# Attention contexts as three fp16 passes over halved probabilities and values, one step later, with the softmax scale moved into the mask pass

## The chip, the cores and the metric

The kernel runs on one core of one Trainium2 chip. The metric is device time in microseconds (us), lower is better: the median of the runs of one program. The engines are PE (TensorE), DVE (VectorE), ACT (ScalarE), POOL (GpSimd) and SP (SyncE, which here only issues DMAs).

## What is computed

Two layers of graph attention with a residual, on 128 graphs of 128 nodes with 384 features in fp32, six heads of 64. The reference, cut down:

```python
def layer(h, Wq, bq, Wk, bk, Wv, bv, Wf, bf, mask):      # h is (128, 128, 384)
    q, k, v = heads(h @ Wq + bq), heads(h @ Wk + bk), heads(h @ Wv + bv)
    scores = einsum('bhqd,bhkd->bhqk', q, k) / sqrt(64)
    probs = softmax(scores + where(mask, 0, -9e15), axis=-1)
    ctx = einsum('bhqk,bhkd->bhqd', probs, v)
    return merge_heads(ctx) @ Wf + bf
for l in (0, 1):
    x = x + layer(relu(layernorm(x)), *weights[l], adj)
```

## The kernel before

Four graphs make a group, a group in one layer makes a unit, and there are 64 units; `A` and `B` are the last two. Slot `t` has four **steps** (i = 0 to 3), and in each step every engine works on several graphs at different stages, given as an offset from graph (t, i): the scores of graphs 0 and +1, softmax of -1, the transposition of the probabilities of -2, the projections of +4, and so on. `over_slots` runs slots 1 to 61; what stands ahead of it and the last units are written out by hand. All synchronisation is by semaphores, and each engine works through its own list in the order in which the code issues it. Nothing is reordered at run time, so an instruction that waits holds everything behind it on its engine.

**PE.** An even step (i = 0, 2) does the scores of two graphs, then the contexts of two graphs (`pair_at`), four pieces of the Q and K projections (`project_qk`), one value projection (`project_v`) and one output projection (`output`). An odd step has five pieces, a value projection and an output projection. All products but the contexts are already three fp16 passes over a high and a low half (`three`: hi*hi, hi*lo, lo*hi). The contexts (`apply_probs`) are fp32: six products per graph, each with a 128x64 stationary operand (the values of one head), where even heads write the lower 64 partitions of the bank and odd heads the upper 64.

**PSUM banks.** `ps_shared[0]` and `ps_shared[1]` are used in turn by contexts, value projections and output projections. So `project_v` waits until the context that stood in its bank has been read out. That reading is `ctx_hi` on ACT (`ct_hi`, the fp16 high half) and then `ctx_lo` on DVE (`ct_lo`, context minus high half, counted by `ct_set`).

**DVE** does per step: `probs_turn` (32x32 block transposition of the probabilities), `add_residual`, `h_turn`, `statistics`, `invert_sums`, `mask_and_max` (per head: scores plus mask, and the row maximum), in even steps two `ctx_lo`, and `qk_lo_out` for each finished chunk of Q or K.

**ACT** does `exp` (six heads), `ctx_hi`, `qk_hi_out`, `relu`, `h_hi`, `v_out` (the values from PSUM) and the mask. **POOL** does the small norm arithmetic, `add_out_bias`, `scale_probs`, `negate_max` (row maximum times the softmax scale, negated, as the bias of exp) and `h_lo`. **SP** moves the transposed blocks through DRAM and back (`keep_probs`, `bring_probs`, and the same for h), loads x and the adjacency and stores the output.

The lines that set PE's wait in an even step, where graph (t + 1, i) minus 7 is the second graph of the pair whose contexts the same step has just formed:

```python
cu, ci = graph_at(t, i, -7)
elif i % 2 == 0 and exists(cu):
    pe.wait_ge(ct_set, unit_count(cu, PER, ci + 1))
```

Of the kernel before, what the change touches and what calls it, by code (L numbers as in the profile page):

```python
# [21 lines left out]
def build(nc, x, adj, layers, out):  # L22
# [19 lines left out]
    X_BUFFERS = 7  # L42
    CONSTS = 4
# [13 lines left out]
    def exists(t):  # L57
        return 0 <= t <= LAST - 1
# [40 lines left out]
    def pair_at(t, i):  # L99

        return [] if i % 2 else [graph_at(t, i, -4), graph_at(t, i, -3)]


    A, B = LAST - 2, LAST - 1
    SPARE = [(GROUPS - AHEAD - 1 - k) % X_BUFFERS for k in range(2)]

# [4 lines left out]
    with ExitStack() as ctx:  # L111
# [10 lines left out]
        w_raw = [[sb(f"w{n}_raw{l}", [P, KT, H], F32) for n in NAMES] for l in range(LAYERS)]  # L122
# [24 lines left out]
        exp_scale = [sb(f"exp_scale{l}", [P, 1], F32) for l in range(LAYERS)]  # L147
# [28 lines left out]
        v = [sb(f"v{b}", [P, PER, H], F32) for b in range(2)]  # L176
        probs = [sb(f"probs{k}", [P, HEADS, NODES], F32) for k in range(2)]
        row_max = [sb(f"row_max{k}", [P, HEADS], F32) for k in range(2)]
        exp_bias = [sb(f"exp_bias{k}", [P, HEADS], F32) for k in range(2)]
# [49 lines left out]
        v_projected = sem("v_projected")  # L229
        v_set = sem("v_set")  # L230
# [5 lines left out]
        bias_ready = sem("bias_ready")  # L236
# [5 lines left out]
        p_back = [sem(f"p_back{i}") for i in range(PER)]  # L242
        ctx_summed = sem("ctx_summed")
# [56 lines left out]
        def _(sp):  # L300
# [41 lines left out]
            def bring_back(t, i, dram, moved, kept, back, taken):  # L342

                wait(sp, taken, unit_count(t, PER, i - 1))
# [8 lines left out]
            def bring_probs(t, i):  # L353
                bring_back(t, i, p_dram, p_moved, p_kept, p_back, ctx_summed)
# [5 lines left out]
            def bring_h(t, i):  # L360
                bring_back(t - 1, i, h_dram, h_moved, h_kept, h_back, ht_set)
# [7 lines left out]
            def slot(t):  # L369
                for i in range(PER):  # L370
                    pu, pi = graph_at(t, i, -2)
                    hu, hi = graph_at(t, i, 9)
                    su, si = graph_at(t, i, -5)
# [10 lines left out]
                    if exists(pu):  # L384
                        bring_probs(pu, pi)
                    if exists(hu):
                        bring_h(hu, hi)

            def last_units():
                keep_probs(A - 1, 2)  # L390
                store(A - 2, 3)
# [91 lines left out]
        def _(pool):  # L483
# [22 lines left out]
            def negate_max(t, i):  # L506

                wait(pool, exp_done, unit_count(t, PER, i - 1))
                wait(pool, masked, unit_count(t, PER, i + 1))
# [14 lines left out]

            def slot(t):
                for i in range(PER):
                    nu, ni = graph_at(t, i, 10)
                    hu, hi = graph_at(t, i, 8)
                    pu, pi = graph_at(t, i, -1)
                    if exists(nu):  # L530
                        norm(nu, ni)
# [4 lines left out]
                    if exists(t):  # L536
                        negate_max(t, i)
# [3 lines left out]
            def last_units():  # L541
# [3 lines left out]
                negate_max(A, 0)  # L545
                scale_probs(A - 1, 3)
                negate_max(A, 1)
                scale_probs(A, 0)
                negate_max(A, 2)
                scale_probs(A, 1)  # L550
                negate_max(A, 3)
# [3 lines left out]
                negate_max(B, 0)  # L555
                negate_max(B, 1)
                negate_max(B, 2)
                scale_probs(B, 0)
                negate_max(B, 3)
# [27 lines left out]
            negate_max(0, 0)  # L587
            negate_max(0, 1)
# [5 lines left out]
            negate_max(0, 2)  # L594
# [3 lines left out]
            negate_max(0, 3)  # L598
# [8 lines left out]
        def _(pe):  # L607
# [60 lines left out]
            def project_v(t, i):  # L668
# [4 lines left out]
                cu, ci = graph_at(t, i, -7)  # L673
                ou, oi = graph_at(t, i, -9)
# [11 lines left out]
                elif i % 2 and exists(ou):  # L686

                    pe.wait_ge(out_added, unit_count(ou, PER, oi + 1))
                else:
# [24 lines left out]
            def apply_probs(t, i):  # L714
                b = unit_no(t) % 2
# [725 lines left out]
```

## Time and profile before

| | |
|---|---|
| median of 3 runs (lowest to highest) | 1887.63 us (1887.12 to 1888.18) |
| span of the profiled execution | 1888.3 us |
| PE busy | 1863.7 us, 99% |
| ACT busy | 1525.4 us, 81% |
| DVE busy | 1474.6 us, 78% |
| POOL busy | 1182.2 us, 63% |
| granted PE clock, 118 to 1770 us | 1.00 |

The profile gives no other time of the profiled execution than its span, which is 0.7 us above the median. Busy times are unions of the recorded durations of an engine; two neighbours of one engine can overlap in the records, so the cost of an instruction in a row of instructions is the distance from its start to the next start, and that is called its spacing here. A duration is longer than the spacing by the part that overlaps the next.

### The profile page before, as it was taken

What the parts mean: (1) busy time and instruction counts of PE and PEld (TensorE: products, weight loads), DVE (VectorE), ACT (ScalarE), POOL (GpSimd) and SP (SyncE); (2) the same over time, 40 slices, a digit from 0 to 9 for tenths busy, and PEclk for the clock granted to TensorE, in tenths of its full rate; (3) what the DMA queues carried; (4) which work ended last, traced back from release to release, by engine and by line L of the source; (5) the groups of instructions that cost most, each with busy time, mean ns of one, the idle gap of its engine ahead of it and who ended that gap; (6) DMA issues with size and microseconds to landing.
All of it is one profiled execution on the core that took longest, in us unless ns stands there. A gap on an engine that the chain in (4) does not pass through costs nothing.

```text
span 1888.3 us, 51061 instructions
## 1 busy us (share of the span) xinstructions
PE 1863.7 (99%) x15794; PEld 1080.9 (57%) x15794; DVE 1474.6 (78%) x5319; ACT 1525.4 (81%) x4553; POOL 1182.2 (63%) x1797
## 2 busy tenths in 40 slices
PE   7999999999999999999999999999999999999998
PEld 3555555555555555555555555555555555555555
DVE  7887777778777777778777777777777877777776
ACT  5888888888888887888888888888888887888885
POOL 4766666666666666666666666666666666666652
PEclk8999999999999999999999999999999999999999
DMA  6565766666666666666667666666666666665655
GB/s 197 171 182 175 210 201 193 197 181 203 204 199 188 183 195 199 202 193 190 187 196 209 194 193 187 196 199 202 192 199 187 196 203 194 189 181 183 183 168 189
DMA packets 439928, 363.12 MB, mean 192 GB/s; under 512 B 207700, under 2 KB 406888, under 8 KB 439656
## 3 DMA queue, kind: packets, MB, share of 16 engines
q1 hardware_dynamic: 439656, 359.86, 62.8%
q8 instruction: 126, 2.06, 0.5%
q14 instruction: 146, 1.20, 0.2%
HBM read 184.30 MB, written 175.37 MB: 190 GB/s over the span
## 4 chain that ended last, share of the span: by engine, by line
PE 86%; DMA 5%; SPq 5%; DVE 2%; issue 1%; ACT 0%; POOL 0%; DVEq 0%; POOLq 0%; ACTq 0%
PE ps_qk L646 12%; PE ps_qk L647 12%; PE ps_qk L648 12%; PE ps_shared L646 12%; PE ps_shared L648 12%; PE ps_shared L647 12%; PE ps_shared L734 9%; PE ps_scores L754 6%; SPq L347 3%; DMA p_dram<-p_blocks 2%; DMA p_moved<-p_dram 2%; SPq L310 1%; DMA wk_raw<-in_L_gnn_Wk 0%; DVE h_blocks L1184 0%; DVE largest L1101 0%
## 5 line engine op out<-in xcount | busy, mean ns | idle before, releaser
L944 ACT ACTIVATE probs<-probs,exp_bias,exp_scale 128x128 f32<-128x128 f32 x1512 | 723.2, 483 | 1.2 <-POOL exp_bias L510 1.2
L515 POOL TENSOR_TENSOR probs<-probs,row_rcp 128x768 f32<-128x768 f32 x252 | 370.8, 1471 | 530.3 <-DVE row_rcp L1208 530.3
L1218 DVE SCALAR_TENSOR_TENSOR qk_lo<-ps_qk,qk_bias,qk_hi 128x512 f16<-128x512 f32 x384 | 285.9, 748 | 129.7 <-ACT qk_hi L927 127.0
L1238 DVE CUSTOM_DVE_ANT_0 probs<-ps_scores,mask 128x128 f32<-128x128 f32 x1512 | 340.1, 287 | 1.1 <-issue 0.6
L920 ACT ACTIVATE v<-ps_shared 128x384 f32<-128x384 f32 x252 | 124.0, 492 | 250.9 <-PE ps_shared L648 250.7
L1248 DVE SCALAR_TENSOR_TENSOR x_tile<-ps_shared,out_scale,x_tile 128x384 f32<-128x384 f32 x256 | 157.9, 617 | 208.2 <-PE ps_shared L648 207.0
L927 ACT ACTIVATE qk_hi<-ps_qk,qk_bias 128x512 f16<-128x512 f32 x384 | 258.9, 674 | 38.1 <-PE ps_qk L648 38.1
L944 ACT ACTIVATION_READ_ACCUMULATOR probs<-probs,exp_bias,exp_scale 128x1 f32 x1512 | 288.0, 190 | 0.0
L522 POOL TENSOR_TENSOR ht_lo<-h_moved,ht_hi 128x384 f16<-128x384 f32 x252 | 231.8, 920 | 44.5 <-ACT ht_hi L911 43.9
L504 POOL TENSOR_TENSOR x_tile<-x_tile,out_bias 128x384 f32<-128x384 f32 x256 | 257.6, 1007 | 1.1 <-DVE out_bias L1167 1.1
L646 PE MATMUL ps_shared<-wf_hi,ct_hi 128*128 128x384 f16 x768 | 250.4, 326 | 0.0
L647 PE MATMUL ps_shared<-wf_lo,ct_hi 128*128 128x384 f16 x768 | 250.4, 326 | 0.0
L648 PE MATMUL ps_shared<-wf_hi,ct_lo 128*128 128x384 f16 x768 | 250.4, 326 | 0.0
L1184 DVE STREAM_TRANSPOSE p_blocks<-probs 128x768 f32<-128x768 f32 x252 | 244.0, 968 | 5.3 <-POOL probs L515 5.1
L646 PE MATMUL ps_shared<-wv_hi,ht_hi 128*128 128x384 f16 x756 | 247.2, 327 | 0.0
L647 PE MATMUL ps_shared<-wv_lo,ht_hi 128*128 128x384 f16 x756 | 247.1, 327 | 0.0
L648 PE MATMUL ps_shared<-wv_hi,ht_lo 128*128 128x384 f16 x756 | 247.0, 327 | 0.0
L646 PE MATMUL ps_qk<-ht_hi,wq_hi 128*128 128x512 f16 x576 | 219.5, 381 | 0.0
L646 PE MATMUL ps_qk<-ht_hi,wk_hi 128*128 128x512 f16 x576 | 219.0, 380 | 0.0
L647 PE MATMUL ps_qk<-ht_lo,wq_hi 128*128 128x512 f16 x576 | 218.8, 380 | 0.0
L648 PE MATMUL ps_qk<-ht_hi,wq_lo 128*128 128x512 f16 x576 | 218.8, 380 | 0.0
L647 PE MATMUL ps_qk<-ht_lo,wk_hi 128*128 128x512 f16 x576 | 218.3, 379 | 0.0
(134 smaller groups left out, 3577.5 us busy)
## 6 DMA issues: line engine op xcount, KB each, us to landing
p_dram<-p_blocks SPq DMA_DIRECT2D x256, 384.0 KB, 2.4
p_moved<-p_dram SPq DMA_DIRECT2D x1024, 96.0 KB, 2.4
h_dram<-h_blocks SPq DMA_DIRECT2D x252, 192.0 KB, 2.3
h_moved<-h_dram SPq DMA_DIRECT2D x1008, 48.0 KB, 2.0
x_tile<-in_x SPq DMA_DIRECT2D x128, 192.0 KB, 2.9
out_x<-x_tile SPq DMA_DIRECT2D x128, 192.0 KB, 2.7
adj_u<-in_adj SPq DMA_DIRECT2D x64, 64.0 KB, 2.5
wv_raw<-in_L_gnn_Wv SPq DMA_DIRECT2D x2, 576.0 KB, 4.8
```

The costliest lines, as they stand in the source:

```text
L504: nc.gpsimd.tensor_tensor(xs, xs, out_bias[l][:, :], ALU.add).then_inc(res_ready, 1)
L515: nc.gpsimd.tensor_tensor(probs_of(t, i), probs_of(t, i), row_rcp[i % 2][:, :].rearrange("p (a o) -> p a o", o=1) .to_broadcast([P, HEADS, ...
L522: nc.gpsimd.tensor_tensor(in_order(ht_lo[b][:, :, rows]), moved_in_order(h_moved[i % 2]), in_order(ht_hi[b][:, :, rows]), ALU.subtract).th ...
L646: pe.matmul(acc, a_hi, b_hi, start=first, stop=False)
L647: pe.matmul(acc, a_hi, b_lo, start=False, stop=False)
L648: return pe.matmul(acc, a_lo, b_hi, start=False, stop=last)
L734: mm = pe.matmul(ctx_bank(i)[odd * DH:(odd + 1) * DH, c * P:(c + 1) * P], v[b][:, i, hd * DH:(hd + 1) * DH], turned[:, odd * PAIRS + c, :, :],
L927: nc.scalar.activation(qk_hi[b][:, chunk, :], ps_qk[chunk % QK_BANKS][:, :], ACT.Identity, bias=qk_bias[layer_of(t)][:, chunk // KT, chunk ...
L944: ins = nc.scalar.activation(tile[:, s, :], tile[:, s, :], ACT.Exp, bias=exp_bias[i % 2][:, s:s + 1], scale=exp_scale[layer_of(t)][:, :], ...
L1184: return nc.vector.transpose(out.rearrange("p b (c k) -> p b c k", c=cols), view.rearrange("p (c b r) -> p b c r", c=cols, b=QUADS))
L1218: nc.vector.scalar_tensor_tensor(out=qk_lo[b][:, chunk, :], in0=ps_qk[chunk % QK_BANKS][:, :], scalar=qk_bias[layer_of(t)][:, chunk // KT, ...
L1238: ins = nc.vector.tensor_tensor_reduce(tile[:, s, :], score_bank(i, s // PAIRS)[:, (s % PAIRS) * P:(s % PAIRS + 1) * P], mask[b][:, i, :], ...
```

## The change

1. **Contexts.** For units 2 to 60 (`halved`) ACT makes an fp16 high half of the returned probabilities (`p_hi`, 128x768) and POOL the low half (`p_lo`). The values are split as well: `v_out` writes the fp16 high half and a new `v_lo` on DVE the low half, from PSUM. `apply_probs` then runs three fp16 passes of six 128x64 products instead of one fp32 pass. The halves of the probabilities lie over the raw weights of layer 0, the halves of a value row over the fp32 row.
2. **One step later.** Contexts go from graphs (-4, -3) to (-5, -4) in an even step, outputs from -4 to -5, residuals from -5 to -6. Values are kept in ten slots. The banks of value projections swap with the contexts. In even steps DVE now does `add_residual` ahead of `probs_turn`.
3. **Scale in the mask pass.** `mask_and_min` multiplies the scores by `minus_scale` (a 128x1 tensor, the softmax scale negated), adds a mask of opposite sign and takes the minimum; exp then uses -1.0 as an immediate scale and the minimum as its bias. `negate_max` on POOL is gone.

The core of the diff (the second line of `pair_at`, and the last units, are shifted in the same manner; `mask_and_max` is renamed in all its calls):

```diff
-        return [] if i % 2 else [graph_at(t, i, -4), graph_at(t, i, -3)]
+        return [] if i % 2 else [graph_at(t, i, -5), graph_at(t, i, -4)]
...
+    def halved(t):
+        return HALVED <= t < A - 1
...
-            return ps_qk[i % 2] if t == B else ps_shared[1] if t == 1 else ps_shared[1 - i % 2]
+            return ps_qk[i % 2] if t == B else ps_shared[1 - i % 2] if t == 0 else ps_shared[1] if t == 1 else ps_shared[i % 2]
...
-                nc.gpsimd.tensor_scalar(exp_bias[i % 2][:, :], row_max[i % 2][:, :], exp_scale[layer_of(t)][:, :],
-                                        -1.0, ALU.mult, ALU.mult).then_inc(bias_ready, 1)
...
+            def p_lo(t, i):
+                pool.wait_ge(p_hi_set, halved_count(t, i))
+                nc.gpsimd.tensor_tensor(p_part(i, 1), p_moved[i % 2][:, :, :].rearrange("p a n -> p (a n)"), p_part(i, 0),
+                                        ALU.subtract).then_inc(p_set, 1)
...
-                cu, ci = graph_at(t, i, -7)
-                ou, oi = graph_at(t, i, -9)
+                cu, ci = graph_at(t, i, -8)
+                ou, oi = graph_at(t, i, -10)
...
+                if halved(t):
+                    pe.wait_ge(p_set, halved_count(t, i))
+                    terms = [(v_part(t, i, a), p_part(i, b)) for a, b in ((0, 0), (1, 0), (0, 1))]
...
                 for c in range(PAIRS):
...
+                    for k, (values, turned) in enumerate(terms):
+                        turned = turned.rearrange("p (a s k) -> p s a k", a=QUADS, s=HEADS)
+                        for odd in range(2):
+                            hd = 2 * c + odd
+                            mm = pe.matmul(ctx_bank(i)[odd * DH:(odd + 1) * DH, c * P:(c + 1) * P],
+                                           values[:, hd * DH:(hd + 1) * DH], turned[:, odd * PAIRS + c, :, :],
+                                           start=k == 0, stop=k == len(terms) - 1)
...
+            def p_hi(t, i):
...
+                act.wait_ge(p_back[i], unit_count(t, 16 * QUADS, 16 * QUADS))
+                act.wait_ge(ctx_summed, unit_count(t, PER, i - 1))
+                nc.scalar.activation(p_part(i, 0), p_moved[i % 2][:, :, :].rearrange("p a n -> p (a n)"), ACT.Copy
+                                     ).then_inc(p_hi_set, 1)
...
-                                               bias=exp_bias[i % 2][:, s:s + 1], scale=exp_scale[layer_of(t)][:, :],
+                                               bias=row_min[i % 2][:, s:s + 1], scale=-1.0,
...
+            def v_lo(t, i):
+                dve.wait_ge(v_hi_set, halved_count(t, i))
+                nc.vector.tensor_tensor(v_part(t, i, 1), v_bank(t, i)[:, 0:H], v_part(t, i, 0), ALU.subtract
+                                        ).then_inc(v_set, 1)
...
-                        mask[b][:, i, :], 1.0, -3.0e38, ALU.add, ALU.max, row_max[i % 2][:, s:s + 1])
+                        mask[b][:, i, :], minus_scale[layer_of(t)][:, :], 3.0e38, ALU.add, ALU.min,
+                        row_min[i % 2][:, s:s + 1])
...
+                    if i % 2 == 0 and exists(ou):
+                        add_residual(ou, oi)
                     if exists(pu):
                         probs_turn(pu, pi)
-                    if exists(ou):
+                    if i % 2 and exists(ou):
                         add_residual(ou, oi)
+                    if i % 2 and halved(vu):
+                        v_lo(vu, vi)
...
+                    if i % 2 and halved(t + 1):
+                        v_lo(t + 1, i)
```

**DVE across the start of an even step.** Before, from the last two `qk_lo_out` of the odd step to the two `ctx_lo` of the even one (p_blocks is `probs_turn`, x_tile `add_residual`, row_rcp `invert_sums`, the cut rows are the other heads of the mask pass):

```order
L1218 SCALAR_TENSOR_TENSOR qk_lo<-ps_qk,qk_bias,qk_hi 128x512 x2
L1184 STREAM_TRANSPOSE p_blocks<-probs 128x768
L1248 SCALAR_TENSOR_TENSOR x_tile<-ps_shared,out_scale,x_tile 128x384
L1184 STREAM_TRANSPOSE h_blocks<-h 128x384
L1179 BN_STATS stats<-x_tile 128x6
L1181 BN_AGGR mean_var<-stats 128x2
L1208 RECIPROCAL row_rcp<-row_sum 128x6
L1238 ISA probs,row_max<-ps_scores,mask 128x128
...
L1212 TENSOR_TENSOR ct_lo<-ps_shared,ct_hi 128x384 x2
L1218 SCALAR_TENSOR_TENSOR qk_lo<-ps_qk,qk_bias,qk_hi 128x512
```

And now, at the same place:

```order
L1269 SCALAR_TENSOR_TENSOR qk_lo<-ps_qk,qk_bias,qk_hi 128x512 x2
L1258 TENSOR_TENSOR v<-ps_shared,v 128x384
L1300 SCALAR_TENSOR_TENSOR x_tile<-ps_shared,out_scale,x_tile 128x384
L1230 STREAM_TRANSPOSE p_blocks<-probs 128x768
L1230 STREAM_TRANSPOSE h_blocks<-h 128x384
L1225 BN_STATS stats<-x_tile 128x6
L1227 BN_AGGR mean_var<-stats 128x2
L1254 RECIPROCAL row_rcp<-row_sum 128x6
L1289 ISA probs,row_min<-ps_scores,mask,minus_scale 128x128
...
L1263 TENSOR_TENSOR ct_lo<-ps_shared,ct_hi 128x384 x2
```

A `v_lo` has come in ahead of the residual, and the transposition of the probabilities, which stood ahead of the residual, stands behind it, between the residual and `ctx_lo`. The mask pass reads one operand more.

**PE in an even step.** Before, with the first row of each run of products and what it waits for (cut rows are further products of the same run):

```order
L754 MATMUL ps_scores2<-qk_hi0 128x128 [waits masked]
...
L734 MATMUL ps_shared0<-p_moved0,v1 64x128 [waits p_back0,v_set]
L734 MATMUL ps_shared0<-p_moved0,v1 64x128 x5
L734 MATMUL ps_shared1<-p_moved1,v1 64x128 [waits p_back1,v_set,out_added]
L734 MATMUL ps_shared1<-p_moved1,v1 64x128 x5
L646 MATMUL ps_qk0<-ht_hi1,wq_hi0 128x512 [waits qk_set,ht_set]
...
L646 MATMUL ps_qk1<-ht_hi1,wq_hi0 128x512 [waits qk_set]
...
L646 MATMUL ps_shared1<-wv_hi0,ht_hi1 128x384 [waits ct_set,ht_set]
...
L646 MATMUL ps_shared0<-wf_hi0,ct_hi0 128x384 [waits ct_set]
```

And now, at the same place:

```order
L779 MATMUL ps_scores2<-qk_hi0 128x128 [waits masked]
...
L759 MATMUL ps_shared1<-p_half1,v 64x128 [waits p_set,v_set]
L759 MATMUL ps_shared1<-p_half1,v 64x128 x17
L759 MATMUL ps_shared0<-p_half0,v 64x128 [waits p_set,v_set,out_added]
L759 MATMUL ps_shared0<-p_half0,v 64x128 x17
L665 MATMUL ps_qk0<-ht_hi1,wq_hi0 128x512 [waits qk_set,ht_set]
...
L665 MATMUL ps_qk1<-ht_hi1,wq_hi0 128x512 [waits qk_set]
...
L665 MATMUL ps_shared0<-wv_hi0,ht_hi1 128x384 [waits ct_set,ht_set]
...
L665 MATMUL ps_shared1<-wf_hi1,ct_hi1 128x384 [waits ct_set]
```

The contexts have 18 products per graph instead of 6 and wait for the halves. The order of the runs is the same, and the value projection still goes to the bank of the second context and waits for its `ct_set`; the bank numbers have swapped.

## Rows read from the trace of the kernel before

**Rows 1.** The page: busy time, then shares of the ending chain.

```profile
PE 1863.7 (99%) x15794; PEld 1080.9 (57%) x15794; DVE 1474.6 (78%) x5319; ACT 1525.4 (81%) x4553; POOL 1182.2 (63%) x1797
...
PE 86%; DMA 5%; SPq 5%; DVE 2%; issue 1%; ACT 0%; POOL 0%; DVEq 0%; POOLq 0%; ACTq 0%
```

**Rows 2.** Busy times in the steady stretch (start:end, length, each engine, PEclk).

```profile
118.00:1770.00 1652.00, 1647.72 (x14065) 959.52 (x14064) 1292.71 (x4694) 1355.78 (x4067) 1054.30 (x1604) 1.00 0.64 194
```

**Rows 3.** Waits in 118:1770 (total us, times, longest).

```profile
PE ps_shared L734 <- DMA p_moved<-p_dram: 4.0, 8, 0.8
DVE x_tile L1248 <- PE ps_shared L648: 191.9, 228, 1.6
DVE qk_lo L1218 <- ACT qk_hi L927: 120.4, 115, 1.7
```

**Rows 4.** Timeline of PE (start us, duration us), a pair of steps.

```profile
906.69 0.23 PE L754 MATMUL ps_scores<-qk_hi 64*128 64x128 f16 x2
...
907.79 1.53 PE L734 MATMUL ps_shared<-p_moved,v 128*64 128x128 f32 x24
909.26 0.39 PE L646 MATMUL ps_qk<-ht_hi,wq_hi 128*128 128x512 f16 x1
...
911.86 0.33 PE L646 MATMUL ps_shared<-wv_hi,ht_hi 128*128 128x384 f16 x1
...
921.04 0.23 PE L754 MATMUL ps_scores<-qk_hi 64*128 64x128 f16 x2
```

**Rows 5.** Timeline of DVE in the even step that starts there.

```profile
905.44 0.97 DVE L1184 STREAM_TRANSPOSE p_blocks<-probs 128x768 f32<-128x768 f32 x1
906.86 0.62 DVE L1248 SCALAR_TENSOR_TENSOR x_tile<-ps_shared,out_scale,x_tile 128x384 f32<-128x384 f32 x1 [0.45 <-PE ps_shared L648]
907.40 0.57 DVE L1184 STREAM_TRANSPOSE h_blocks<-h 128x384 f32<-128x384 f32 x1
...
908.78 0.19 DVE L1208 RECIPROCAL row_rcp<-row_sum 128x6 f32<-128x6 f32 x1 [0.15 <-ACT probs L944]
908.93 0.29 DVE L1238 CUSTOM_DVE_ANT_0 probs<-ps_scores,mask 128x128 f32<-128x128 f32 x1
...
910.20 1.02 DVE L1212 TENSOR_TENSOR ct_lo<-ps_shared,ct_hi 128x384 f16<-128x384 f32 x2
```

**Rows 6.** Timeline of DVE in the set-up.

```profile
24.49 0.14 DVE L1153 TENSOR_SCALAR mask_shift<-exp_inverse 128x1 f32<-128x1 f32 x1
24.55 0.35 DVE L1155 TENSOR_SCALAR qk_bias<-bias_raw,b_scale 128x3 f32<-128x3 f32 x2
24.81 0.67 DVE L1091 TENSOR_SCALAR x_tile<-ones,bias_raw 128x128 f32<-128x128 f32 x3
...
55.95 0.98 DVE L1184 STREAM_TRANSPOSE p_blocks<-probs 128x768 f32<-128x768 f32 x1 [0.80 <-POOL probs L515]
56.85 0.13 DVE L1134 TENSOR_SCALAR bound<-largest_all 128x3 f32<-128x3 f32 x1
```

**Rows 7.** Groups by line and shape: four kinds of weight load.

```profile
L734 PEld LDWEIGHTS ps_shared<-p_moved,v 128*64 128x64 f32 x3072 | 166.2, 137 | 26.8 <-issue 10.9 <-DVE x_tile L1248 2.1 <-ACT v L920 0.8
...
L754 PEld LDWEIGHTS ps_scores<-qk_lo,qk_hi 64*128 64x128 f16 x1536 | 75.1, 94 | 0.0
...
L642 PEld LDWEIGHTS ps_shared<-wf_raw,x_tile 128*128 128x128 f32 x6 | 1.1, 190 | 0.7
...
L658 PEld LDWEIGHTS ps_qk<-ident,h 128*128 128x128 f32 x6 | 0.7, 140 | 1.6 <-ACT h L897 1.6
```

**Rows 8.** Timeline of ACT in an odd step.

```profile
918.00 0.52 ACT L911 ACTIVATE ht_hi<-h_moved 128x384 f16<-128x384 f32 x1
```

**Rows 9.** Groups by line and shape: three of POOL.

```profile
L515 POOL TENSOR_TENSOR probs<-probs,row_rcp 128x768 f32<-128x768 f32 x252 | 370.8, 1471 | 530.3 <-DVE row_rcp L1208 530.3
...
L504 POOL TENSOR_TENSOR x_tile<-x_tile,out_bias 128x384 f32<-128x384 f32 x256 | 257.6, 1007 | 1.1 <-DVE out_bias L1167 1.1
...
L510 POOL TENSOR_SCALAR exp_bias<-row_max,exp_scale 128x6 f32<-128x6 f32 x256 | 76.0, 297 | 21.6 <-DVE row_max L1238 16.9 <-ACT x_tile L944 3.8 <-issue 0.6
```

More of the change, by code:

```diff
@@ L42, in build @@
     X_BUFFERS = 7
+    V_SLOTS = 10
     CONSTS = 4
@@ L121, in build @@
         NAMES = ("q", "k", "v", "f")
-        w_raw = [[sb(f"w{n}_raw{l}", [P, KT, H], F32) for n in NAMES] for l in range(LAYERS)]
+        p_half = [sb(f"p_half{k}", [P, KT, 2 * H], F16) for k in range(2)]
+        w_raw = [[sb(f"w{n}_raw{l}", [P, KT, H], F32)[:, :, :] if l or j >= 2 else p_half[j][:, :, :].bitcast(F32)
+                  for j, n in enumerate(NAMES)] for l in range(LAYERS)]
         w_hi = [[sb(f"w{n}_hi{l}", [P, KT, H], F16) for n in NAMES] for l in range(LAYERS)]
@@ L146, in build @@
         both = sb("both", [P, 2], F32)
-        exp_scale = [sb(f"exp_scale{l}", [P, 1], F32) for l in range(LAYERS)]
+        minus_scale = [sb(f"minus_scale{l}", [P, 1], F32) for l in range(LAYERS)]
         out_scale = [sb(f"out_scale{l}", [P, 1], F32) for l in range(LAYERS)]
@@ L242, in build @@
         p_back = [sem(f"p_back{i}") for i in range(PER)]
+        p_hi_set = sem("p_hi_set")
+        p_set = sem("p_set")
         ctx_summed = sem("ctx_summed")
@@ L340, in keep_blocks, with bring_back @@
                              ).then_inc(kept[i], 16)
[L342 to L344 removed]
+            def bring_back(t, i, dram, moved, kept, back):
                 wait(sp, kept[i], unit_count(t, 16, 16))
@@ L353, in bring_probs @@
             def bring_probs(t, i):
-                bring_back(t, i, p_dram, p_moved, p_kept, p_back, ctx_summed)
+                du, di = graph_at(t, i, -2)
+                if halved(du):
+                    sp.wait_ge(p_set, halved_count(du, di))
+                else:
+                    wait(sp, ctx_summed, unit_count(t, PER, i - 1))
+                bring_back(t, i, p_dram, p_moved, p_kept, p_back)
             def keep_h(t, i):
@@ L383, in slot @@
                         load_x(t + 4, i)
-                    if exists(pu):
+                    late = i % 2 and pu < HALVED
+                    if exists(pu) and not late:
                         bring_probs(pu, pi)
@@ L387, in slot @@
                         bring_h(hu, hi)
+                    if exists(pu) and late:
+                        bring_probs(pu, pi)
             def last_units():
                 keep_probs(A - 1, 2)
+                store(A - 2, 2)
                 store(A - 2, 3)
@@ L535, in slot @@
                         scale_probs(pu, pi)
-                    if exists(t):
-                        negate_max(t, i)
+                    if halved(lu):
+                        p_lo(lu, li)
                     if exists(hu):
@@ L714, in apply_probs @@
             def apply_probs(t, i):
-                b = unit_no(t) % 2
-                vu, vi = graph_at(t, i, 7)
-                if t == 0 and i < 2:
-                    pe.wait_ge(v_set, unit_count(1, PER, PER))
+                vu, vi = graph_at(t, i, 8)
+                if i % 2 and vu < B:
+                    pe.wait_ge(v_set, unit_count(vu, PER, vi + 1))
+                else:
+                    wait(pe, out_added, unit_count(t, PER, i - 1))
+                    pe.wait_ge(v_set, unit_count(t, PER, i + 1))
@@ L790, in last_units @@
                 score(A, 0)
+                apply_probs(A - 2, 3)
                 project_qk(B, 0)
                 score(A, 1)
+                project_qk(B, 1)
+                project_qk(B, 2)
+                output(A - 2, 3)
                 score(A, 2)
-                for piece in range(1, 6):
+                for piece in range(3, 6):
                     project_qk(B, piece)
@@ L968, in slot @@
                             ctx_hi(cu, ci)
+                    lu, li = graph_at(t, i, -3)
+                    if halved(lu):
+                        p_hi(lu, li)
                     if exists(t + 1):
```

129 lines of the change are left out of this document (64 added, 65 removed).

## The prediction

> **What bounds the kernel now.** The page comes first: PE is busy 99% of the span, and 86% of the chain that ended last is PE's [rows 1]. The busy times of the steady stretch from 118 to 1770 us say the same: 1647.7 of 1652 us, at a granted clock of 1.00, with ACT at 1355.8 (82%), DVE at 1292.7 (78%) and POOL at 1054.3 (64%) [rows 2]. The waits of that stretch show the other side: PE waits 4.0 us in all, while DVE waits 191.9 us for PE's output projections and 120.4 us for ACT's qk_hi [rows 3]. So PE's own list is the bound, and shorter contexts would shorten the kernel, as long as nobody is later than PE.
>
> The timeline of PE gives the pattern, which repeats every two steps [rows 4]. I count from S, the first score of an even step (906.69). Contexts start at S+1.10 (907.79), the Q/K pieces at S+2.57 (909.26), the value projection at S+5.17 (911.86), and the next even step at S+14.35 (921.04). From the value projection to the next S is 9.18 us. The contexts of two graphs take 1.47 us, the scores ahead of them (36 fp16 products of 128 columns, in pairs on two halves of the array) 1.10 us.
>
> DVE in the same step [rows 5]: it transposes the probabilities at 905.44, ahead of the even step. The residual starts at S+0.17, released by the end of PE's output projection, and then come h_turn, statistics, invert_sums, six heads of the mask pass from 908.93, and two ct_lo from 910.20, which end at 911.22, S+4.53. The value projection needs the second of them. **Its slack is 0.64 us**, and it is the tightest of PE's waits that the change touches.
>
> **The change part by part.**
>
> *Contexts on PE.* 36 fp16 products take the place of 12 fp32 products (24 records). Both run as pairs, even and odd heads on different columns. The nearest row for 36 fp16 products of 128 columns in pairs is the scores' run, 1.10 us [rows 4]. That is 0.37 us less per pair of steps. The bounds are 1.10 below and 2.11 above (the load rival, below). I take 1.10, so PE alone would reach the value projection at S+4.80. 59 units are halved, that is 118 pairs of steps: 118 x 0.37 = 44 us, if nobody else is late.
>
> *DVE's chain to ct_lo.* This is where I expect the end of the wait to move. Three things change in it.
> 1. The residual is still released by PE at S+0.17. The new v_lo ahead of it costs no more than a ct_lo (1.02 for two [rows 5], so 0.51; same columns, same source) and falls into the place that the transposition leaves: 905.44 to 906.86 is 1.42 us, of which ACT's p_hi may take up to 1.0 by making the last qk_hi later. I cost it at nothing; if the cover is gone it adds up to 0.1 to 0.5.
> 2. The transposition of the probabilities now stands behind the residual. Its spacing is 56.85 - 55.95 = 0.90 us [rows 6]. In the place where it stood it was hidden by the wait for PE; here nothing hides it.
> 3. The mask pass reads its scale as a 128x1 tensor instead of an immediate. The trace has no such pass, but it has small DVE operations of both kinds: a start to the next start is 0.06 us with immediates (24.49 to 24.55) and 0.13 us with one 128x1 tensor (two in 24.55 to 24.81) [rows 6]. Bounds: nothing, and 0.07 us a head. As the resolution of these starts is 0.01, I take 0.065, six times 0.39 us per graph.
>
> The chain from the residual to the end of ct_lo was 4.36 us, with 0.15 idle before invert_sums [rows 5]. With the transposition ahead of it invert_sums comes later than ACT's last exp, so that idle time goes: 4.36 - 0.15 + 0.90 + 0.39 = 5.50. ct_lo ends at S+5.67; with 0.03 for the signal (no row shows it, 0 to 0.1) the value projection starts at S+5.70 instead of S+5.17. **PE then stands 0.90 us in every even step, ahead of the value projection, and the pair of steps is 0.53 us longer than before.** Behind the waiting project_v stand the output projection and all of the odd step, so the 9.18 us to the next S move as a block, and the residual that begins the next chain moves with them: nothing is caught up. There are 61 slots of this form with two even steps each, 122 x 0.53 = 65 us. The order of DVE holds in slot 1 too, where contexts are fp32; there it is only the wait that is shorter.
>
> *ACT.* p_hi copies 768 columns where h_hi copies 384 in 0.52 us [rows 8], so 1.04 at most, 236 times, 245 us. With 1355.8 that is 1601 in a stretch that grows to some 1712: 94% at the upper bound, under PE. It delays qk_hi in each step and with it qk_lo, whose slack to the next scores is covered by DVE's wait for qk_hi, 1.05 us in the mean of 115 [rows 3]. Cost nothing.
>
> *POOL.* p_lo lies between scale_probs, also 768 columns (1.47 us), and twice add_out_bias (2 x 1.01) [rows 9]; I take 1.8. 236 x 1.8 = 425 us come in, about 70 us of negate_max (0.30 each) go: 1054.3 + 425 - 70 = 1409 of 1712, 82%. Its result is needed a step later. POOL waits 530 us for invert_sums [rows 9], over 2 us each time, and p_lo falls into that wait. Cost nothing; it would take 2.5 us a piece to change this.
>
> *SP.* It issues the same DMAs. bring_probs now waits for p_lo of two graphs before instead of the contexts, which are later; the keep of the even step is issued up to 2 us later, because the transposition is, and its p_hi comes in the next step behind exp. Hidden by the extra step. *DVE in all*: 1292.7 + 230 x 0.51 + 230 x 0.39 = 1500 of 1712, 88%.
>
> *First and last units*: fp32 as before, the same PE work one step later, a POOL link less. Within 2 us, taken as 0.
>
> **Sum.** 1888.3 + 65 = 1953 for a profiled execution; its span is 0.7 above the median of the runs, so 1952.
>
> **A rule against the trace.** A product needs its weights. An fp32 load of 128x64 is recorded at 137 ns, of 128x128 at 190 ns, so 64 columns cost 53 ns over a base of 84; but the load for a transposition, 128 columns in one pass, is 140 ns, 56 over that base, so 28 for 64 columns [rows 7]. At 28 two loads just fit beside a pair of products. The Trainium skill ("TensorE: Matmul & The Clock Gate", sections on LDWEIGHTS and on Fast Weight Load) says that a load takes its columns divided by 1.2, in ns, and that the fast load is on only for 128 columns that are not fp32. By that rule a head's load is 53 ns, and the sum would be that of the first rival.
>
> **The rivals.**
> - *Weight loads bound the contexts.* If an fp16 load of 64 columns costs the 53 ns that fp32 shows [rows 7], 36 loads are 1.92 us, plus the 0.19 that the fp32 run has over its 24 x 53 ns: 2.11 us. The value projection would come at 1.10 + 2.11 + 2.60 = S+5.81, later than DVE's chain allows: +0.64 in 118 pairs, +0.53 in four, 1966. For it: the fp32 run fits 24 x 53 ns just as well as paired products. Against it: the 56 ns of the one-pass load.
> - *The 128x1 scale costs nothing*, being read while the pass before it drains. Then the chain is 5.11, the value projection at S+5.31, +0.14 x 122 = 17 us: 1905.
> - *PE keeps the lead, faster.* If ct_lo were done by S+4.80, the 44 us would come out whole: 1888.3 - 44 = 1844. Place: the same wait of project_v. It needs a chain of 4.60 us from the residual. It decides at 4.97: above that the pair is longer than before. For it: DVE is idle 22% of the stretch; against it: that idle time lies ahead of the residual and of qk_lo, not in this chain.
> - *The terms cancel*, chain at 4.97: no change, 1888.
>
> **How the numbers follow.** The forecast 0.45, loads 0.20, no cost of the scale 0.20, PE in the lead 0.09, cancelling 0.06. Faster and slower begin at 0.2%, about what a measurement of this kernel can tell from no change: 0.09 faster, 0.06 same, 0.85 slower. The range leaves out the last two: from under 1905 (an error of 0.05 in the chain is 6 us) to 6 above 1966, which is 1899 to 1972. The forecast's own range is 1938 to 1962.
>
> **What the profile would show.** The context run of two graphs at 1.1 us (2.1 if loads bind). A wait of PE in ps_shared for DVE's ct_lo, 0.9 us in the mean, about 120 times, 110 us in all; DVE's wait for the output projection still there. Spacing of a head in the mask pass 0.275 us, against (910.20 - 908.93) / 6 = 0.21 now [rows 5]. I am wrong if PE shows no wait for ct_lo, if the mask pass keeps its spacing, or if PE waits for p_set or v_set instead.

## The result, and the profile after

The changed kernel takes 1950.1 us in the median (1948.7 to 1951.6, four runs), the kernel before 1887.9 beside it. The ratio is 1.033, with a 95% interval of 1.0316 to 1.0342: slower, and 2 us from the forecast. The profiled execution has a span of 1946.9 us.

The page of the changed kernel, busy time and shares of the ending chain; it answers to [rows 1].

```profile
PE 1838.3 (94%) x17210; PEld 1040.0 (53%) x17210; DVE 1640.3 (84%) x5555; ACT 1549.7 (80%) x4789; POOL 1485.0 (76%) x1777
...
PE 56%; DVE 33%; issue 7%; POOL 1%; DMA 1%; SPq 1%; ACT 1%; DVEq 0%; POOLq 0%; ACTq 0%
```

PE fell from 99% to 94% busy, and a third of the chain has gone over to DVE. The steady stretch, now 118 to 1830 us, and its waits on three queues (total us, times, longest) answer to [rows 2, 3].

```profile
118.00:1830.00 1712.00, 1633.21 (x15551) 927.52 (x15546) 1453.66 (x4949) 1395.93 (x4320) 1360.38 (x1613) 1.00 0.63 188
```

```profile
DVE x_tile L1300 <- PE ps_shared L667: 209.6, 220, 1.8
PEld ps_shared L665 <- issue: 129.0, 114, 1.9
PE ps_shared L665 <- DVE ct_lo L1263: 76.7, 115, 1.4
...
DVE qk_lo L1269 <- ACT qk_hi L969: 33.5, 61, 4.9
```

One wait is new: PE stands for DVE's `ct_lo` 115 times, ahead of the value projection, and so does the weight load in front of it. The granted clock is 1.00 in both stretches, so the clock has no part in it. DVE still waits 209.6 us for PE over both kinds of step, in spite of being the one that is late: in an even step DVE first waits for PE's output projection, and then PE waits for DVE's `ct_lo`.

PE's timeline of one pair of steps (start us, duration us, operation), as in [rows 4]:

```profile
906.77 0.23 PE L779 MATMUL ps_scores<-qk_hi 64*128 64x128 f16 x2
...
907.88 1.20 PE L759 MATMUL ps_shared<-p_half,v 128*64 128x128 f16 x36
909.01 0.39 PE L665 MATMUL ps_qk<-ht_hi,wq_hi 128*128 128x512 f16 x1
...
911.39 0.38 PE L667 MATMUL ps_qk<-ht_hi,wq_lo 128*128 128x512 f16 x1
912.43 0.32 PE L665 MATMUL ps_shared<-wv_hi,ht_hi 128*128 128x384 f16 x1 [0.66 <-DVE ct_lo L1263]
...
921.61 0.23 PE L779 MATMUL ps_scores<-qk_hi 64*128 64x128 f16 x2
```

S is 906.77. Contexts start at S+1.11, the Q/K pieces at S+2.24, so the contexts' run is 1.13 us, against 1.47. The value projection starts at S+5.66, against 5.17, and the next even step 9.18 us after that, as before: the pair takes 14.84 us, against 14.35. Pieces of 512 columns start 0.22 us apart, so without a wait the value projection would have started at 911.61, S+4.84. PE stands 0.82 us. The record says 0.66 because the piece's own record (0.38) runs on past the 0.22; sums over this wait come out too small by that much each.

DVE's timeline of the same step answers to [rows 5].

```profile
906.00 0.55 DVE L1258 TENSOR_TENSOR v<-ps_shared,v 128x384 f16<-128x384 f32 x1
906.94 0.62 DVE L1300 SCALAR_TENSOR_TENSOR x_tile<-ps_shared,out_scale,x_tile 128x384 f32<-128x384 f32 x1 [0.39 <-PE ps_shared L667]
907.48 0.97 DVE L1230 STREAM_TRANSPOSE p_blocks<-probs 128x768 f32<-128x768 f32 x1
908.37 0.54 DVE L1230 STREAM_TRANSPOSE h_blocks<-h 128x384 f32<-128x384 f32 x1
...
909.48 0.17 DVE L1254 RECIPROCAL row_rcp<-row_sum 128x6 f32<-128x6 f32 x1
909.63 0.35 DVE L1289 CUSTOM_DVE_ANT_0 probs<-ps_scores,mask,minus_scale 128x128 f32<-128x128 f32 x1
...
911.27 1.02 DVE L1263 TENSOR_TENSOR ct_lo<-ps_shared,ct_hi 128x384 f16<-128x384 f32 x2
```

From the residual's start to the end of the second `ct_lo` it is 912.29 - 906.94 = 5.35 us, against 4.36. The residual still starts at S+0.17, the transposition of the probabilities behind it takes 0.89 to the next start, and a head of the mask pass (911.27 - 909.63) / 6 = 0.273 us, against 0.21.

61 slots with two pairs each, 122 x 0.49 = 60 us, where the spans differ by 1946.9 - 1888.3 = 58.6. The two numbers are near each other, but the difference isn't made up of 122 equal pieces. Here is where PE starts the scores of some graphs, counted from 0 over both layers:

| scores start at (us) | before | after | behind by |
|---|---|---|---|
| graph 4, the first step of slot 1 | 67.2 | 68.8 | 1.6 |
| graph 16, six pairs later | 157.4 | 165.1 | 7.8 |
| graph 244, 114 pairs later | 1801.4 | 1857.1 | 55.7 |
| end of the span | 1888.3 | 1946.9 | 58.6 |

Six pairs at 0.48 would be 2.9 us behind, so the start-up adds 4.9 us, and behind graph 244 another 2.9 us come in. The 114 pairs between them lose 47.9 us, which is 0.42 each. The reason is in the kernel before: 15 of its context runs in the steady stretch are longer than the usual 1.46 us, by 7.4 us in all (the recorded waits for the DMA of the probabilities, 4.0 us [rows 3], are a part of it), and in the changed kernel, whose contexts come a step later, that excess is 0.6 us. It is 0.6 too in the kernel below with `ct_lo` first, where PE has the lead, so it isn't PE's new wait that hides it.

The groups of the added and changed operations (count, busy us, mean ns):

```profile
L986 ACT ACTIVATE probs<-probs,row_min 128x128 f32<-128x128 f32 x1512 | 582.8, 390 | 2.5 <-DVE row_min L1289 2.5
L1289 DVE CUSTOM_DVE_ANT_0 probs<-ps_scores,mask,minus_scale 128x128 f32<-128x128 f32 x1512 | 430.9, 348 | 1.7 <-issue 1.2
L552 POOL TENSOR_TENSOR p_half<-p_moved,p_half 128x768 f16<-128x768 f32 x236 | 387.4, 1642 | 2.0 <-ACT p_half L961 2.0
...
L961 ACT ACTIVATE p_half<-p_moved 128x768 f16<-128x768 f32 x236 | 196.5, 833 | 4.4 <-DMA p_moved<-p_dram 3.3 <-issue 1.0
...
L759 PEld LDWEIGHTS ps_shared<-p_half,v 128*64 128x64 f16 x4248 | 122.2, 110 | 13.1 <-DVE v L1258 0.9
```

### The profile page after: what moved, and what is told of

It reads as the page before. It is cut to its first block, busy times and chain, and to the rows that moved or that the text cites. A ratio compares the mean times of both kernels' runs of the same rounds, so it can differ in the third digit from the quotient of the medians.

```text
span 1946.9 us, 54319 instructions
## 1 busy us (share of the span) xinstructions
PE 1838.3 (94%) x17210; PEld 1040.0 (53%) x17210; DVE 1640.3 (84%) x5555; ACT 1549.7 (80%) x4789; POOL 1485.0 (76%) x1777
## 3 DMA queue, kind: packets, MB, share of 16 engines
q8 instruction: 137, 2.24, 0.5%
## 4 chain that ended last, share of the span: by engine, by line
PE 56%; DVE 33%; issue 7%; POOL 1%; DMA 1%; SPq 1%; ACT 1%; DVEq 0%; POOLq 0%; ACTq 0%
PE ps_shared L665 13%; PE ps_shared L667 12%; PE ps_shared L666 12%; DVE probs L1289 11%; PE ps_qk L665 6%; PE ps_qk L667 6%; PE ps_qk L666 6%; DVE p_blocks L1230 6%; DVE ct_lo L1263 6%; DVE h_blocks L1230 3%; DVE stats L1225 3%; DVE qk_lo L1269 1%; DVE x_tile L1300 1%; SPq L367 1%; DMA p_dram<-p_blocks 1%
## 5 line engine op out<-in xcount | busy, mean ns | idle before, releaser
L986 ACT ACTIVATE probs<-probs,row_min 128x128 f32<-128x128 f32 x1512 | 582.8, 390 | 2.5 <-DVE row_min L1289 2.5
L1289 DVE CUSTOM_DVE_ANT_0 probs<-ps_scores,mask,minus_scale 128x128 f32<-128x128 f32 x1512 | 430.9, 348 | 1.7 <-issue 1.2
L552 POOL TENSOR_TENSOR p_half<-p_moved,p_half 128x768 f16<-128x768 f32 x236 | 387.4, 1642 | 2.0 <-ACT p_half L961 2.0
L948 ACT ACTIVATE v<-ps_shared 128x384 f16<-128x384 f32 x236 | 115.6, 490 | 262.2 <-PE ps_shared L667 262.2
L1269 DVE SCALAR_TENSOR_TENSOR qk_lo<-ps_qk,qk_bias,qk_hi 128x512 f16<-128x512 f32 x384 | 276.0, 745 | 39.8 <-ACT qk_hi L969 39.5
L986 ACT ACTIVATION_READ_ACCUMULATOR probs<-probs,row_min 128x1 f32 x1512 | 287.0, 190 | 0.0
```

The lines of the kernel that those rows point to most:

```text
L552: nc.gpsimd.tensor_tensor(p_part(i, 1), p_moved[i % 2][:, :, :].rearrange("p a n -> p (a n)"), p_part(i, 0), ALU.subtract).then_inc(p_set, 1)
L986: ins = nc.scalar.activation(tile[:, s, :], tile[:, s, :], ACT.Exp, bias=row_min[i % 2][:, s:s + 1], scale=-1.0, accum_out=row_sum[i % 2][ ...
L1269: nc.vector.scalar_tensor_tensor(out=qk_lo[b][:, chunk, :], in0=ps_qk[chunk % QK_BANKS][:, :], scalar=qk_bias[layer_of(t)][:, chunk // KT, ...
L1289: ins = nc.vector.tensor_tensor_reduce(tile[:, s, :], score_bank(i, s // PAIRS)[:, (s % PAIRS) * P:(s % PAIRS + 1) * P], mask[b][:, i, :], ...
```

## The experiments

Each kernel was timed beside the kernel before on the same chip. "V" is where the value projection of an even step starts, counted from S; it and the pair are medians of the steady stretch. The kernel before took 1885.1 to 1888.9 us in these comparisons, so a difference between two rows is good to a few us.

| run | median us | ratio to before, 95% | pair us | V |
|---|---|---|---|---|
| the change | 1950.1 | 1.0316 to 1.0342 | 14.84 | 5.66 |
| turn ahead | 1897.3 | 1.0030 to 1.0060 | 14.35 | 5.17 |
| immediate | 1905.9 | 1.0076 to 1.0106 | 14.48 | 5.30 |
| both | 1860.2 | 0.9834 to 0.9864 | 14.02 | 4.84 |
| ct_lo first | 1855.9 | 0.9810 to 0.9839 | 14.02 | 4.84 |
| one pass | 1950.6 | 1.0325 to 1.0355 | 14.84 | 5.66 |
| before, with scale | 1891.4 | 1.0019 to 1.0037 | 14.36 | 5.17 |
| before, turn behind | 1899.5 | 1.0058 to 1.0083 | 14.48 | 5.30 |
| qk_hi first | 1855.4 | 0.9824 to 0.9851 | 14.02 | 4.84 |

**The transposition back ahead of the residual** in the even steps, all else as in the change.

```
-                    if i % 2 == 0 and exists(ou):
-                        add_residual(ou, oi)
                     if exists(pu):
                         probs_turn(pu, pi)
-                    if i % 2 and exists(ou):
+                    if exists(ou):
                         add_residual(ou, oi)
```

> The changed kernel (1950 us, 14.84 us per pair of steps) with the transposition of the probabilities put back ahead of the residual in even steps. Theory D (the chain of DVE from the residual to ct_lo ends PE's wait): the transposition then fills the 0.4 us that DVE waits for PE and only the rest stands ahead of the residual, which starts at about S+0.59 instead of S+0.17; the chain behind it loses 0.89. The value projection comes at about S+5.2 instead of S+5.66: 0.47 less in 122 pairs, about 57 us, 1893. Rival L (the fp16 contexts and their weight loads make PE itself longer): no change, 1950. Rival H (the halves of probabilities or values come late): no change or slower.

1897.3 us: 53 less than the change, for an edit of order alone. DVE's timeline of an even step with S = 1214.79:

```profile
1214.02 0.55 DVE L1258 TENSOR_TENSOR v<-ps_shared,v 128x384 f16<-128x384 f32 x1
1214.48 0.97 DVE L1230 STREAM_TRANSPOSE p_blocks<-probs 128x768 f32<-128x768 f32 x1
1215.38 0.57 DVE L1300 SCALAR_TENSOR_TENSOR x_tile<-ps_shared,out_scale,x_tile 128x384 f32<-128x384 f32 x1
...
1218.77 1.02 DVE L1263 TENSOR_TENSOR ct_lo<-ps_shared,ct_hi 128x384 f16<-128x384 f32 x2
```

`ct_lo` ends at S+5.00, 0.52 earlier, not 0.89. Ahead of the residual the transposition is only partly covered: v_lo stands there now too, and the residual starts at S+0.59 with no wait at all. PE's wait for `ct_lo` is still there, but small (118 to 1770 us; total us, times, longest):

```profile
PE ps_shared L665 <- DVE ct_lo L1263: 16.0, 66, 0.6
```

**The mask pass with an immediate.** The scale is -1.0 instead of the 128x1 tensor; the softmax scale is left out of the computation.

```
-                        mask[b][:, i, :], minus_scale[layer_of(t)][:, :], 3.0e38, ALU.add, ALU.min,
+                        mask[b][:, i, :], -1.0, 3.0e38, ALU.add, ALU.min,
```

> The changed kernel with an immediate, -1.0, in place of the 128x1 scale of the mask pass; the softmax scale is thereby left out, so only the time counts. Theory D with a cost of the scale of 0.06 us a head: the chain is 0.37 shorter, 122 times, 45 us: 1905. D without such a cost: 1950. Rivals L and H: 1950.

1905.9 us, 44 less than the change. The mask pass, and PE's wait from 118 to 1770 us:

```profile
L1289 DVE CUSTOM_DVE_ANT_0 probs<-ps_scores,mask 128x128 f32<-128x128 f32 x1512 | 340.1, 287 | 1.9 <-issue 1.6
```

```profile
PE ps_shared L665 <- DVE ct_lo L1263: 35.1, 113, 1.0
```

One operand kind is worth 348 - 287 = 61 ns an operation, six times 0.37 us a graph, and V moves by 0.36. The rival of a free scale falls.

**Both edits together**, again without the softmax scale.

> Both edits together: transposition ahead of the residual, and an immediate in the mask pass (the softmax scale is left out). Theory D: the chain would let the value projection start at about S+4.8, where PE's own work ends too, so PE is the bound again and the pair is near 14.0 us: 1845 to 1850. Rival L: at least 1950. If the two edits simply added, 1848 as well, so the wait of PE for ct_lo is what to look at: it should be nearly gone.

1860.2 us, 1.5% less than before. PE's wait for `ct_lo` is gone from the stretch from 118 to 1770 us but for five times:

```profile
PE ps_shared L665 <- DVE ct_lo L1263: 0.9, 5, 0.2
```

The pair is 14.02 us, 0.33 less than before, which is what the contexts gave (1.47 - 1.13). 53 + 44 = 97 us for the edits apart, 90 for both. PE's own list stops the gain at V = S+4.84, where the two gains added would give 5.66 - 0.49 - 0.36 = S+4.81; that is 3 or 4 of the 7 us, and the rest is within the intervals of the ratios. The time is 10 us above what was expected; the experiment on ct_lo, next, bears on that.

**ct_lo ahead of the mask pass.** The whole computation of the change, with one call moved on DVE.

```
+                    for cu, ci in pair_at(t, i):
+                        if exists(cu):
+                            ctx_lo(cu, ci)
                     if exists(t):
                         mask_and_min(t, i)
-                    for cu, ci in pair_at(t, i):
-                        if exists(cu):
-                            ctx_lo(cu, ci)
```

> The changed kernel, complete, with the two ct_lo of an even step put ahead of the mask pass on DVE. Theory D: ACT has the second ct_hi ready at about S+2.9, when DVE is there too, so ct_lo ends at about S+3.9, under the S+4.84 where PE's own pieces end. No wait of PE is left in even steps, the pair is 14.0 us, and the 44 us of shorter contexts come out: 1845 to 1850, faster than both kernels. Rival L: 1950 or little less. A new wait could be that of exp for the mask pass, which is 1 us later, but it has over 2 us.

1855.9 us, 1.7% faster than before and 4.8% than the change. Its page, and DVE's and PE's timelines of an even step with S = 866.40:

```profile
PE 1823.4 (98%) x17210; PEld 1051.9 (57%) x17210; DVE 1629.2 (88%) x5555; ACT 1554.6 (84%) x4789; POOL 1486.3 (80%) x1777
...
PE 85%; DVE 4%; DMA 4%; SPq 3%; issue 2%; POOL 1%; ACT 1%; POOLq 0%; DVEq 0%; ACTq 0%
```

```profile
866.57 0.62 DVE L1300 SCALAR_TENSOR_TENSOR x_tile<-ps_shared,out_scale,x_tile 128x384 f32<-128x384 f32 x1
867.11 0.97 DVE L1230 STREAM_TRANSPOSE p_blocks<-probs 128x768 f32<-128x768 f32 x1
...
869.19 0.98 DVE L1263 TENSOR_TENSOR ct_lo<-ps_shared,ct_hi 128x384 f16<-128x384 f32 x2
870.09 0.34 DVE L1289 CUSTOM_DVE_ANT_0 probs<-ps_scores,mask,minus_scale 128x128 f32<-128x128 f32 x1
```

```profile
866.40 0.23 PE L779 MATMUL ps_scores<-qk_hi 64*128 64x128 f16 x2
...
871.23 0.33 PE L665 MATMUL ps_shared<-wv_hi,ht_hi 128*128 128x384 f16 x1
...
880.42 0.23 PE L779 MATMUL ps_scores<-qk_hi 64*128 64x128 f16 x2
```

DVE does the same work in the same number of instructions, with the transposition behind the residual and the dear mask pass, but `ct_lo` ends at S+3.77 and PE has the chain again. The mask pass starts at S+3.69, 0.83 us later than in the change (S+2.86), and no wait of PE shows it. That settles that the loss lay in the order of DVE's queue ahead of one wait and not in DVE's load: DVE is 88% busy here and 84% in the slower kernel.

The time is 6 to 11 us above the 1845 to 1850 us that were expected. The steady pairs are at 14.02, but the first ones are longer; PE's waits between 68 and 165 us are these:

```profile
PE ps_scores L779 <- DVE qk_lo L1269: 5.0, 2, 2.7
PE ps_qk L665 <- DVE qk_lo L1269: 2.1, 2, 1.1
PE ps_shared L759 <- DVE v L1258: 2.1, 2, 1.4
```

That is 9.2 us; before, the waits there were 0.8, and one of 2.0 at 67.2 us, which answers to the first of these (2.4 at 70.4). 6.7 of the 9.2 us end by 103.3 us, while DVE is splitting the second layer's weights (until 101.9) or has just done it. The other 2.5 come later, and no run shows what causes them.

**One pass.** Of the three passes of the halved contexts two are left out, the changed kernel otherwise.

```
-                    terms = [(v_part(t, i, a), p_part(i, b)) for a, b in ((0, 0), (1, 0), (0, 1))]
+                    terms = [(v_part(t, i, a), p_part(i, b)) for a, b in ((0, 0),)]
```

> The changed kernel with only the first of the three passes of the halved contexts (high by high; the two others are left out, so only the time counts). It takes some 0.75 us of PE work out of every pair of steps. Theory D: PE only waits longer for ct_lo, which is not moved, so 1950 within 4 us. Rival L, and any theory in which PE's products set the time: 118 x 0.75, 88 us faster, 1862.

1950.6 us: two thirds of the contexts' products are worth nothing. PE's timeline, S = 907.52:

```profile
907.52 0.23 PE L779 MATMUL ps_scores<-qk_hi 64*128 64x128 f16 x2
...
908.63 0.53 PE L759 MATMUL ps_shared<-p_half,v 128*64 128x128 f16 x12
909.09 0.39 PE L665 MATMUL ps_qk<-ht_hi,wq_hi 128*128 128x512 f16 x1
...
913.18 0.32 PE L665 MATMUL ps_shared<-wv_hi,ht_hi 128*128 128x384 f16 x1 [1.33 <-DVE ct_lo L1263]
```

The run falls from 1.13 to 0.46 us, the recorded wait behind it grows from 0.66 to 1.33, and V stays at S+5.66. 24 products less make 0.67 us, 0.028 each.

**The kernel before with the scale in the mask pass**: `negate_max` out of POOL, the 128x1 scale in the mask pass, exp with -1.0 and the row's least value as bias.

```
-                        mask[b][:, i, :], 1.0, -3.0e38, ALU.add, ALU.max, row_max[i % 2][:, s:s + 1])
+                        mask[b][:, i, :], minus_scale[layer_of(t)][:, :], 3.0e38, ALU.add, ALU.min,
+                        row_max[i % 2][:, s:s + 1])
...
-                                               bias=exp_bias[i % 2][:, s:s + 1], scale=exp_scale[layer_of(t)][:, :],
+                                               bias=row_max[i % 2][:, s:s + 1], scale=-1.0,
...
```

> The kernel before with the third part of the change alone: softmax scale as a 128x1 tensor in the mask pass, exp with an immediate scale, no negate_max on POOL. Theory D: six times 0.06 us more in the chain, ct_lo ends at about S+4.8 to 4.9, still ahead of the value projection at S+5.17 (S+5.05 if the signal takes 0.1), so no change, 1888 within 4 us. So the scale costs time only together with the transposition. A theory in which DVE's total load counts: 122 x 2 x 0.37 us, up to 90 us slower.

1891.4 us, 1.0028 [1.0019, 1.0037] of before, from 11 runs. The steady pairs are unchanged, 14.36 us, though the mask pass is at 348 ns as in the change. DVE's timeline of an even step with S = 908.79:

```profile
909.99 0.52 DVE L1156 BATCH_NORM_STATS2 stats<-x_tile 128x6 f32<-128x384 f32 x1
910.54 0.18 DVE L1158 BATCH_NORM_AGGREGATE mean_var<-stats 128x2 f32<-128x6 f32 x1
910.64 0.17 DVE L1185 RECIPROCAL row_rcp<-row_sum 128x6 f32<-128x6 f32 x1
...
912.42 1.01 DVE L1189 TENSOR_TENSOR ct_lo<-ps_shared,ct_hi 128x384 f16<-128x384 f32 x2
```

`ct_lo` ends at S+4.64, only 0.11 later than before and not 0.37 (0.13 in the median of the steady steps). From the statistics' start to the reciprocal's it is 0.65 us, against 0.89 before [rows 5]: the idle time ahead of `invert_sums` is gone here too, without the transposition. It was a wait for ACT's exp [rows 5], which is shorter in this kernel (see the part on the prediction). So most of the 0.37 us of a graph was paid for by this idle time, and the rest fits into the slack. The small loss is outside the steady pairs. In the profiled execution slot 1 starts at 70.2 us against 67.2, at graph 16 the kernel is 2.3 us behind, at the last scores 0.1, and the other 2.5 of its 2.6 us come behind them. The causes are open.

**The kernel before with the transposition behind the residual** in the even steps.

```
+                    if i % 2 == 0 and exists(ou):
+                        add_residual(ou, oi)
                     if exists(pu):
                         probs_turn(pu, pi)
-                    if exists(ou):
+                    if i % 2 and exists(ou):
                         add_residual(ou, oi)
```

> The kernel before with one edit: in even steps DVE does the residual ahead of the transposition. Theory D: ct_lo ended at S+4.53 with 0.24 us of it slack behind the statistics; now 4.53 - 0.24 + 0.89 = S+5.18, with 0.14 for the signal S+5.32 for the value projection instead of S+5.17: 0.15 x 122, 18 us slower, 1906. Rivals L and H, which need the new contexts: no change, 1888.

1899.5 us, 0.7% slower. DVE's timeline with S = 1217.00:

```profile
1217.18 0.62 DVE L1248 SCALAR_TENSOR_TENSOR x_tile<-ps_shared,out_scale,x_tile 128x384 f32<-128x384 f32 x1 [1.35 <-PE ps_shared L648]
...
1221.11 1.02 DVE L1212 TENSOR_TENSOR ct_lo<-ps_shared,ct_hi 128x384 f16<-128x384 f32 x2
```

`ct_lo` ends at S+5.13 and V comes at S+5.27 to 5.30: 0.13 us a pair, 16 us by 122 of them, 14 measured. The move costs 0.6 us of chain (4.53 to 5.13). Between the end of `ct_lo` and the first product there are 0.14 us here, so of the 0.64 us that were called slack only 0.50 could be used, and they take all but 0.1 of the 0.6.

**qk_hi ahead of h_hi on ACT**, on top of ct_lo first, in the even steps.

```
+                    if exists(t + 1) and i % 2 == 0:
+                        for chunk in chunks_done(i, 1):
+                            qk_hi_out(t + 1, chunk)
                     if exists(hu):
                         h_hi(hu, hi)
```

> The kernel with ct_lo ahead of the mask pass (1856 us, pair 14.02 us, which is PE's own work) and, in ACT's even steps, qk_hi ahead of h_hi, so that qk_hi no longer waits for the DMA that brings h back (0.4 to 0.8 us in even steps). Theory D says that PE is the bound there, so only the few pairs over 14.02 can shrink: 1856 or up to 3 us less. If ACT's wait for h were still part of what PE waits for, it would be 10 us or more.

1855.4 us, an interval that overlaps that of ct_lo first. ACT's wait for h, over the whole run, with ct_lo first and then here:

```profile
ACT ht_hi L940 <- DMA h_moved<-h_dram: 25.2, 35, 2.1
```

```profile
ACT ht_hi L940 <- DMA h_moved<-h_dram: 2.8, 5, 1.2
```

22 of 25 us of this wait were removed and no time came of it: ACT, 84% busy, was not what PE's next work waited for at that place.

## Why the prediction was right

**The mechanism is shown** from both sides. Each of the two additions to DVE's chain, taken out alone, gives back 53 and 44 us; both out, or `ct_lo` merely ahead of the mask pass, put PE in the lead and the kernel below before. Put alone into the kernel before, the scale leaves the pairs as they are and the transposition costs 14 us. So neither addition is the cause alone. The 0.64 us that were read from [rows 4, 5] hold two different things, and the runs tell them apart: 0.14 us from the end of `ct_lo` to the product, and 0.50 us of true slack. Ahead of `invert_sums` there are another 0.24 us of idle time in the chain. Alone, the scale lengthens the chain by 0.37 - 0.24 = 0.13 us and fits; the transposition by 0.89 - 0.27 = 0.62 (the 0.24, and 0.03 by which `h_turn` behind it is shorter), 0.12 too much; together, as the 0.24 can be used only once, by 0.37 + 0.89 - 0.27 = 0.99, 0.49 too much. Those are the 0, 0.12 and 0.48 us by which the pairs grew in the three kernels.

**The contexts** took 1.13 us for two graphs, where 1.10 was taken from the scores' run; PE alone reaches the value projection at S+4.84, not 4.80. Then 0.34 us a pair is what the halving frees, some 40 us and not 44.

**DVE's chain** was 5.35 us where the sum said 5.50, and here two errors met. The transposition (0.89 for 0.90) and the scale (0.37 for 0.39) were right. But the idle time ahead of `invert_sums` was larger than 0.15: from the statistics' start to the reciprocal's it is now 0.65 us, and 0.89 before, so 0.24 vanished, and the step from the reciprocal to the first head stayed at 0.15. The rest is 0.03 and less in each operation. Against that, the signal and the weight load from the end of `ct_lo` to the first product took 912.43 - 912.29 = 0.14 us where 0.03 was taken, outside its bounds of 0 to 0.1. The two cancel: V at S+5.66 where S+5.70 was said, and 0.49 us a pair for 0.53. 122 x 0.53 = 65 us were forecast, and the median moved by 62.

**Luck in the total.** The sum put the start-up and the last units at 0 and gave the contexts' later step no gain. By the table of starts above, the start-up costs 4.9 us and the end 2.9 us beyond the pairs, and the waits of the contexts that vanish with the later step give back some 7 us. These terms cancel as well. The step of 0.48 us a pair is well forecast; that the total is within 2 us of 1952 is in part chance.

**The forms said of the profile**: the wait is there, 115 times in the steady stretch and 122 in the whole run, for "about 120". Its recorded total over the whole run is 83.8 us and not 110, and 0.16 each is lost to the overlap of records; at 0.82 a time it is 100. The spacing of a head is 0.273 for 0.275.

**The covers held.** p_hi took 833 ns for a bound of 1040, p_lo 1642 for 1.8 us, and POOL is 79% busy in the stretch for 82%. DVE is at 1454 us and not 1500: v_lo takes 0.46 us to the next start and not 0.51, and the scale 0.37 a graph, which makes 1292.7 + 230 x 0.83 = 1484. Most of the other 30 us are tails of records: `mean_var` (0.18 us) stood ahead of idle time and counted in full, and now the reciprocal follows 0.10 us after its start, which takes 0.08 x 230 = 18 us out of the busy time. The rest is not explained. What was not foreseen is ACT: predicted up to 94%, it is 82% busy (1396 of 1712). exp reads one 128x1 tensor less, and its mean went to 390 ns from 483, 230 x 6 x 0.093 = 128 us, which pays for two thirds of p_hi. It changed nothing in the time of the change, where the transposition uses up the idle time ahead of `invert_sums` in any case, but it was a real effect of the third part that the sum left out. The Trainium skill ("ScalarE: Activation LUTs", in "What ACT_TABLE_LOAD costs") says that each pointer operand of shape [128,1] adds about 93 ns to an ACTIVATE; the trace agrees to the nanosecond.

**The load rival is refuted.** It needed a contexts' run of 2.11 us; it is 1.13. One product with its load takes 0.028 us (one pass against three). What falls is the rival's sum, in which 36 loads stand one after another. They don't: 4248 loads with records of 110 ns make 467 us, but the time in which any of them ran is 122.2 us (the PEld row above), and the two loads of a pair start within 0.01 us of each other. The prediction's own account, a load of 28 ns, isn't shown by that either. Its 28 came from the row of 140 ns [rows 7], and the same load into another bank (`ps_scores`) has 212 ns in the same trace; and the fp16 load of 128 columns, 98 ns there, has a shorter record than this one of 64. The rule of the Trainium skill that was weighed, "TensorE: Matmul & The Clock Gate" on LDWEIGHTS and on Fast Weight Load, makes a 64-column fp16 load 53 ns. Two such loads side by side would fit into the 0.056 us between the pairs, so this run does not decide on the rule, only against loads in single file; 110 ns for 64 columns against 98 for 128 agrees with a fast load for 128 columns only.

**Left open**: what delays the start-up in the kernels with the scale in the mask pass (3 us at the start of slot 1 with the scale alone, and 9 us of waits in the first pairs with ct_lo first), and what the last units lose (2.9 us in the change, 2.5 with the scale alone).

## What to carry to other kernels

Where the engine that bounds a kernel gets shorter, look for the wait of its own that comes next and write down its slack, less the time from the awaited result to its user: here that was 0.64 - 0.14 = 0.50 us ahead of one projection, in a queue whose engine was only 78% busy. What was put into that queue between the release and the awaited result counted in full once 0.24 us of idle time in it were used up, and `v_lo`, ahead of the release, cost nothing as long as DVE still had to wait there. So the first repair to try is the order: the awaited `ct_lo` put ahead of six heads that nobody was waiting for turned 3.3% slower into 1.7% faster. Two additions that each fit a slack, or nearly, must be summed before either is called free.

## What the runs showed of the hardware

- A 128x1 tensor in place of an immediate as the scalar of a DVE pass over 128x128 costs 0.06 us an operation (348 against 287 ns), and the same exchange on ACT's exp 0.093 us (483 against 390). Moving a scale from one engine to the other shifts the cost along with it.
- From the end of a DVE operation to the start of the product that waits for it, load included, it is 0.14 us (912.29 to 912.43; and 5.13 to 5.27 in the kernel before with the transposition behind; 0.147 in the median of the steady stretch in both).
- fp16 products of 128 columns with their own 64-column loads, even and odd heads on different columns of the array, run at 0.028 to 0.031 us each, though the record of one load is 110 ns: the loads overlap one another, 467 us of records in 122 us of time.
